# A decoder layer on eight cores: five engines get a new static order of their steps

## The edit

Every step becomes a function of its own for one sequence, one piece or one head, and each engine's list of calls is written anew; the work of each step stays the same. Norms get a semaphore for each of their steps, where they shared `ln_step` and `root_step`. Loads, the order on TensorE, ScalarE, VectorE and GpSimd all change. `up` waits for `xqT_ok` itself, since it may now precede `gate`; a grid piece of w_down waits for the same piece of w_gate to be out. Of the new lists, the parts at the start, at the end of the slots and in the last part are shown.

```diff
+            sp.dma_start(wqk[:], Wqk).then_inc(qk_in, 16)
             sp.dma_start(xT[:], xT_in).then_inc(qk_in, 16)
-            sp.dma_start(wqk[:], Wqk).then_inc(qk_in, 16)
+            sp.dma_start(raw[0][:], w_gate).then_inc(ffn_in[0], 16)
             sp.dma_start(wv[:], Wv).then_inc(v_in, 16)
-            for to, of in ((columns, columns_in), (xwkv, xWkv), (cT_both, ctxT_in)):
+            for to, of in ((columns, columns_in), (cT_both, ctxT_in), (xwkv, xWkv)):
                 sp.dma_start(to[:], of).then_inc(keys_in, 16)
             sp.dma_start(rows[:].rearrange("p r d -> p (r d)"), rows_in.partition_broadcast(N)).then_inc(x_in, 16)
             sp.dma_start(x_nat[:], x_own).then_inc(x_in, 16)
             sp.dma_start(wfc[:], Wfc).then_inc(late_in, 16)
-            sp.dma_start(raw[0][:], w_gate).then_inc(ffn_in[0], 16)
+            sp.dma_start(xwq[:], xWq).then_inc(cross_in, 16)
             sp.dma_start(bq_row[:], bq_in).then_inc(bq_read, 16)
-            sp.dma_start(xwq[:], xWq).then_inc(cross_in, 16)
+            load_scan(0)
             sp.dma_start(raw[1][:], w_up).then_inc(ffn_in[1], 16)
-            stack_keys(0, 0, 1)
-            sp.dma_start(xwo[:], xWo).then_inc(out_in, 16)
-            load_scan(0)
+            stack_keys(0, 0)
+            sp.dma_start(raw[2][:], w_down).then_inc(ffn_in[2], 16)
+            stack_keys(0, 1)
             stack_keys(0, 2)
             load_scan(1)
-            sp.dma_start(raw[2][:], w_down).then_inc(ffn_in[2], 16)
+            stack_keys(1, 0)
             load_scan(2)
-            stack_keys(1, 0, 1)
-            load_scan(3)
+            stack_keys(1, 1)
+            sp.dma_start(xwo[:], xWo).then_inc(out_in, 16)
             stack_keys(1, 2)
-            load_scan(4, 5, 6, 7, 8, 9, 10)
+            load_scan(3, 4, 9, 5, 6, 7, 8, 10)
...
+            queries(0)
+            values(0, 0)
+            turn_x1(1)
+            queries(1)
+            turn_queries(0, 0)
+            turn_queries(0, 1)
             scores(0)
-            queries(1)
             scores(1)
-
+            values(0, 1)
+            values(0, 2)
+            turn_queries(1, 0)
+            scores(2)
             turn_soft(0)
-            scores(2)
+            scores(3)
...
+            scores(14)
+            turn_soft(20)
+            turn_gate_up(0, 0)
+            turn_soft(21)
+            turn_gate_up(0, 1)
+            turn_soft(22)
+            heads_of(4)
+            scores(15)
             turn_heads(0)
-            heads_of(4)
-
-            scores(13)
-            turn_soft(22, 23)
+            turn_soft(23)
+            turn_soft(24)
+            turn_soft(25)
+            heads_of(5)
             turn_att(0)
-
-            scores(14)
-            turn_soft(24, 25)
+            turn_soft(26)
             project_att(0)
-            heads_of(5)
-
-            scores(15)
-            turn_soft(26, 27)
-
-            turn_soft(28, 29)
+            turn_soft(27)
+            turn_soft(28)
+            turn_soft(29)
+            heads_of(6)
+            turn_soft(30)
+            turn_soft(31)
             turn_gate_up(0, 2)
-            heads_of(6)
+            heads_of(7)
             turn_gate_up(1, 0)
-
-            turn_soft(30, 31)
-            turn_gate_up(1, 1, 2)
-            heads_of(7)
+            turn_heads(1)
+            turn_gate_up(1, 1)
+            turn_att(1)
+            turn_gate_up(1, 2)
+            turn_down(0)
+            project_att(1)
             turn_x2(0)
+            turn_down(1)
+            up(0, 0)
             gate(0, 0)
-            turn_heads(1)
-            up(0, 0)
-            turn_att(1)
             gate(0, 1)
-            project_att(1)
             up(0, 1)
-            turn_down(0, 1, 2)
-            turn_hidden(0, 0)
+            turn_down(2)
             turn_x2(1)
             keep_warm(2, bank[4])
             gate(1, 0)
             up(1, 0)
-            turn_hidden(0, 1)
             gate(1, 1)
             up(1, 1)
+            turn_hidden(0, 0)
+            turn_hidden(0, 1)
             down(0, *range(HT))
...
             nc.scalar.activation(silu_table[:, :], clampc[:, :], ACT.Silu)
-            weights_turned(14)
+            weights_turned(28)
+            weights_turned(29)
+            weights_turned(30)
+            weights_turned(31)
             gate_up_kept(0, 2)
+            heads_sum(1)
+            gate_up_kept(1, 0)
             x_magnitude(0)
-            gate_up_kept(1, 0)
-            weights_turned(15)
-            gate_up_kept(1, 1, 2)
+            gate_up_kept(1, 1)
+            att_turned(1)
+            gate_up_kept(1, 2)
+            down_kept(0)
             x2_turned(0)
-            heads_sum(1)
             silu(0, 0)
-            att_turned(1)
+            x_magnitude(1)
             silu(0, 1)
+            down_kept(1)
+            x2_turned(1)
+            down_kept(2)
             hidden_magnitude(0, 0)
-            down_kept(0)
-            down_kept(1)
-            down_kept(2)
-            x_magnitude(1)
+            hidden_magnitude(0, 1)
+            silu(1, 0)
+            silu(1, 1)
             hidden_turned(0, 0)
-            hidden_magnitude(0, 1)
-            x2_turned(1)
-            silu(1, 0)
             hidden_turned(0, 1)
-            silu(1, 1)
...
+            nc.vector.memset(warm[:], TINY).then_inc(warm_ok, 1)
+            scales_of(0, 0)
+            scales_of(0, 1)
+            self_keys()
+            scales_of(0, 2)
+            scales_of(0, 3)
+            self_masked()
+            self_maxima()
+            context_sum(0)
+            context_sum(1)
+            self_inverses()
+            hs_sum(0)
+            hs_statistics(0)
+            hs_moments(0)
+            hs_sum(1)
+            hs_statistics(1)
+            hs_moments(1)
+            keys_left(0, 0)
+            hs_normed(0)
+            hs_normed(1)
+            keys_left(0, 1)
+            scales_of(1, 0)
+            x1_sum(0)
+            x1_statistics(0)
+            x1_moments(0)
+            x1_sum(1)
+            x1_statistics(1)
+            mean_values()
+            x1_normed(0)
+            x1_moments(1)
+            scales_of(1, 1)
+            scales_of(1, 2)
+            scales_of(1, 3)
+            keys_left(1, 0)
+            keys_left(1, 1)
+            x1_normed(1)
+            queries_left(0)
+            queries_middle(0)
+            queries_low(0)
+            queries_kept(0, 0)
+            queries_left(1)
+            queries_middle(1)
             maxima(0)
+            queries_low(1)
             shifts(0)
-            slot(0)
-            queries_split(1)
-            slot(1)
-            slot(2)
-            scales_of(1, 0, 1, 2, 3)
-            slot(3)
-            slot(4)
-            slot(5)
-            scales_of(2, 0, 1, 2, 3)
-            slot(6)
-            slot(7)
-            slot(8)
+            maxima(1)
...
+            maxima(15)
+            heads_inverse(0)
+            clip(25)
+            shifts(15)
             heads_out(0)
-            slot(11)
-            slot(12)
+            replace_nan()
+            clip(26)
+            clip(27)
+            clip(28)
+            clip(29)
+            x2_sum(0)
+            x2_statistics(0)
             x2_moments(0)
-            slot(13)
+            clip(30)
+            clip(31)
             x2_normed(0)
-            slot(14)
-            quantize_x(0, 0, 1, 2, 3)
-            slot(15)
-            quantize_x(0, 6, 7)
+            quantize_x(0, 0)
+            quantize_x(0, 1)
+            quantize_x(0, 2)
+            quantize_x(0, 3)
+            heads_inverse(1)
+            heads_out(1)
+            quantize_x(0, 6)
+            quantize_x(0, 7)
+            x2_sum(1)
+            x2_statistics(1)
+            x2_moments(1)
+            x2_normed(1)
+            quantize_x(1, 0)
+            quantize_x(1, 1)
+            quantize_x(1, 2)
+            quantize_x(1, 3)
             hidden(0, 0)
-            heads_out(1)
-            quantize_hidden(0, 0, 0, 1, 2, 3)
-            x2_moments(1)
+            quantize_x(1, 6)
+            quantize_x(1, 7)
+            quantize_hidden(0, 0, 0)
             hidden(0, 1)
-            x2_normed(1)
-            quantize_x(1, 0, 1, 2, 3)
-            quantize_hidden(0, 0, 6, 7)
-            quantize_x(1, 6, 7)
-            quantize_hidden(0, 1, 0, 1, 2, 3, 6, 7)
+            quantize_hidden(0, 0, 1)
+            quantize_hidden(0, 1, 0)
+            quantize_hidden(0, 0, 2)
+            quantize_hidden(0, 1, 1)
+            quantize_hidden(0, 0, 3)
+            quantize_hidden(0, 1, 2)
+            quantize_hidden(0, 1, 3)
+            quantize_hidden(0, 0, 6)
+            quantize_hidden(0, 1, 6)
+            quantize_hidden(0, 0, 7)
             hidden(1, 0)
-            quantize_hidden(1, 0, 0, 1, 2, 3)
+            quantize_hidden(0, 1, 7)
...
+            weight_grid(0, 0)
+            weight_grid(0, 1)
+            weight_grid(0, 2)
+            weight_grid(0, 3)
```

(257 more changed lines are left out.)

669 lines of the change are left out of this document (347 added, 322 removed).

## The computation

```python
q, k, v = x @ Wq, x @ Wk, x @ Wv                      # one head of 256, causal
h = layer_norm(softmax(mask(q @ k.T / 16)) @ v + v, gamma, beta)
x = layernorm(x + h @ Wfc + bfc)
attn = softmax(clip(split(x @ xWq + bq) @ split(ctx @ xWk + bk).T / 4, -1e4, 1e4))   # 16 heads of 16
attn = where(any(isnan(attn)), 1 / 375, attn)          # over the whole batch
x = layernorm(x + merge(attn @ split(ctx @ xWv + bv)) @ xWo + bo)
gate, up = fp4(x) @ fp4(w_gate).T, fp4(x) @ fp4(w_up).T      # 704 wide
x = layernorm(x + fp4(silu(gate) * up) @ fp4(w_down).T)
# fp4: per block of 16: scale = max(max|x| / 6, 1e-12), then the nearest of 0, .5, 1, 1.5, 2, 3, 4, 6, with sign
```

## The kernel as it stood

| what | value |
|---|---|
| time, median of 3 runs | 159.98 us (158.97 to 161.85) |
| the profiled execution | 158.68 us; span of its slowest core 156.9 us |
| spans of the 8 cores | 151.0 to 156.9 us |
| busy: TensorE matmul, VectorE, GpSimd, ScalarE | 72%, 53%, 46%, 41% of the span |
| chain that ended last | TensorE 41%, VectorE 27%, ScalarE 12%, GpSimd 9%, issue 6%, DMA 3% |
| HBM read | 11.04 MB, 72 GB/s over the span |

### One profiled run, no edit

How to read it: one execution, slowest core, us unless ns; L and a number is a source line. 1 busy time by engine, 2 the same in 40 slices (tenths; PEclk the granted TensorE clock), 3 DMA queues, 4 the chain that set the end, 5 groups by cost and what they waited for, 6 DMA issues and landing times.

```text
span 156.9 us, 1925 instructions; the slowest of 8 cores (151.0 to 156.9 us)
## 1 busy us (share of the span) xinstructions
PE 113.4 (72%) x640; PEld 76.6 (49%) x640; DVE 83.3 (53%) x177; ACT 63.6 (41%) x142; POOL 72.7 (46%) x111
## 2 busy tenths in 40 slices
PE   6899899775477597985973586530687683799960
PEld 2496475543455575555543464320575342356540
DVE  1005866954399605199439247521920558708861
ACT  3013462635754604155743628440674244313210
POOL 7992365196099970000289962499510021210211
PEclk9999999995555555697899569965569999559996
DMA  5989789999997000189200000000000000000001
GB/s 164 232 172 268 287 124 115 247 285 257 119 203 152 5 4 0 36 259 370 119 4 0 0 0 0 4 0 0 0 0 0 0 4 2 0 0 0 0 17 42
DMA packets 5499, 13.69 MB, mean 87 GB/s; under 512 B 753, under 2 KB 2642, under 8 KB 5490
## 3 DMA queue, kind: packets, MB, share of 16 engines
q1 hardware_dynamic: 5490, 13.58, 36.4%
HBM read 11.04 MB, written 0.23 MB: 72 GB/s over the span
## 4 chain that ended last, share of the span: by engine, by line
PE 41%; DVE 27%; ACT 12%; POOL 9%; issue 6%; DMA 3%; POOLq 0%; SPq 0%; DVEq 0%; ACTq 0%
PE ps L296 30%; PE ps L299 11%; DVE ps L1057 5%; DVE clipped L1071 3%; DMA wqk<-in_Wqk 3%; DVE wsc L950 3%; ACT soft L804 2%; POOL wt L1284 2%; POOL wt L1287 2%; ACT prob L712 2%; ACT wdT L712 1%; POOL kparts L1253 1%; DVE raw L939 1%; DVE wsc L956 1%; DVE qslots L1041 1%
## 5 line engine op out<-in xcount | busy, mean ns | idle before, releaser
L299 PE MATMUL ps<-ident,clipped 112*125 112x112 f32 x96 | 20.3, 355 | 17.2 <-DVE clipped L1071 17.1
L299 PEld LDWEIGHTS ps<-ident,clipped 112*125 112x125 f32 x96 | 18.0, 261 | 21.4 <-issue 20.2
L804 ACT ACTIVATE soft<-ps,shift 112x376 f32<-112x376 f32 x32 | 16.7, 577 | 25.5 <-DVE shift L1064 25.5
L1057 DVE TENSOR_REDUCE ps<-ps 112x2 f32<-112x750 f32 x16 | 15.0, 938 | 16.4 <-PE ps L296 16.4
L712 ACT COPY prob<-ps 125x336 f32<-125x336 f32 x32 | 13.3, 447 | 15.7 <-PE ps L299 15.7
L1071 DVE TENSOR_SCALAR clipped<-soft 112x375 f32<-112x375 f32 x32 | 18.7, 595 | 0.0
L1281 POOL TENSOR_SCALAR wuT<-wuT 128x352 f32<-128x352 f32 x4 | 1.9, 479 | 20.1 <-ACT wuT L719 19.9
L296 PE MATMUL ps<-kst,qst 97*112 97x376 bf16 x32 | 9.9, 399 | 0.8 <-issue 0.8
L299 PE MATMUL ps<-ident,raw 128*128 128x128 f32 (+1 forms) x34 | 7.1, 342 | 4.0 <-ACT wgT L712 1.8
L296 PE MATMUL ps<-prob,vx 125*32 125x112 f32 x192 | 8.2, 319 | 1.6 <-ACT vx L712 1.6
L1262 POOL TENSOR_TENSOR wt<-raw,wsc 128x352 f32<-128x352 f32 x12 | 9.0, 786 | 0.1
(11 more groups left out here) (162 smaller groups left out, 243.6 us busy)
## 6 DMA issues: line engine op xcount, KB each, us to landing
scan<-in_scan SPq DMA_DIRECT2D x8, 500.5 KB, 6.1
kst<-kparts SPq DMA_DIRECT2D x12, 188.0 KB, 11.0
kparts<-in_scan SPq DMA_DIRECT2D x2, 500.5 KB, 5.8
raw<-in_w_gate SPq DMA_DIRECT2D x1, 704.0 KB, 11.2
raw<-in_w_up SPq DMA_DIRECT2D x1, 704.0 KB, 11.1
raw<-in_w_down SPq DMA_DIRECT2D x1, 704.0 KB, 12.7
cT<-in_ctxT SPq DMA_DIRECT2D x1, 562.5 KB, 8.7
wqk<-in_Wqk SPq DMA_DIRECT2D x1, 512.0 KB, 4.8
```

The lines of the kernel that those rows point to most:

```text
L299: return nc.tensor.transpose(o, i, idt)
L804: nc.scalar.activation(soft_of(g), score_bank(g)[0:N, 0:NKF], ACT.Exp, bias=shift[:, g:g + 1]).then_inc(exp_ok, 1)
L1057: nc.vector.tensor_reduce(pair[:, :, NKF], pair[:, :, 0:NK], X, ALU.max, negate=True).then_inc(sx_max, 1)
```

## A guess before measuring

No engine alone was taken as the bound, but the order in which five in-order engines wait for one another. Terms -6 -3 -3 +3 gave -9, of which 8 was kept: 152 us, range 145 to 160.

## On the chip

Faster: a run takes 26.7% less time than it did.

The changed kernel takes 118.2 us (median of 4 runs, 116.4 to 121.2) beside 159.7 us for the kernel before in the same comparison: a ratio of 0.733 with a 95% interval of 0.723 to 0.743. The profiled execution of the changed kernel took 116.4 us, and its slowest core spans 114.6 us.

The account below looks back on a forecast made before the run.

Parts of the forecast that it names:

- The wait for the root: At 98 to 112 us, first x2 norm's root waits on GpSimd behind last weights' passes; reordering takes 6 us off.
- The scales between the slots: On VectorE, reductions for the weights' scales, 4.5 us of the chain, move ahead of the slots or spread: 3 us off.
- Some waits come back elsewhere: Allowance on the summed gain of 9 us: only 8 of it is kept, as some waits return in other places.
- The tail: Second sequence's quantization, waiting behind ScalarE's copies of w_down (1.9 us of the chain), goes ahead of most: 3 us off.
- the start: w_gate's 704 KB load ahead of what attention reads, 3.7 us of transfer, partly hidden: 3 us on.
- The clock: TensorE's granted clock may stay as low as the 0.54 of 34 to 44 us; given no separate size.

Follow-up runs that it names:

- the changed kernel with old slots: The changed kernel with the 16 slots alone put back to the old order on TensorE, ScalarE and VectorE: 153.5 us.
- the kernel before with TensorE kept busy: The kernel before, with TensorE multiplying constants into free banks where it waited longest in the slots, early and late, about 15 us of it: 163.8 us.

## Afterwards

### Why the prediction was right in direction and wrong in size

The prediction was 152 us, range 145 to 160, from a sum of -6 -3 -3 +3; the kernel took 118.2 us instead of 159.7. The direction was right, the range far too high.

**The main cause** is the order inside the 16 slots, one for each pair of heads, on TensorE, ScalarE and VectorE together. With that order alone put back, the changed kernel took 153.5 us, so it carries 35.3 of the 41.5 us. The slots, from the first maxima to the last, shrank from 75.3 to 35.6 us on the slowest core, while the stretch ahead of them grew by 1.4 and the one behind them shrank by 4.0. VectorE's idle time in them fell from 34.3 to 3.9 us. Two chains run through the slots: attention's, held up by side steps that wait for another engine, and GpSimd's passes over the weights, held up by small feeding steps that stood late in the lists of ScalarE and VectorE. The feeding undone alone in the changed kernel costs 12.1 us (130.3), nearly all of it behind the slots (55.1 us for 43.4). The rest, some 23 us by subtraction, goes with the place of attention's steps and of TensorE's side work in the three lists, and wasn't split among them.

**The wait for the root, counted as 6 us.** The prediction took 6 us off for a norm that waited for its root on GpSimd, behind passes over w_down. The wait was real: 6.19 us on VectorE, behind passes of 3.60 and 3.53 us. But the prediction treated it as a fault in place, cured by moving the root among the passes and the norm behind the clips, VectorE's last steps of the slots. With the old order in the slots, moving the first sequence's x2 steps behind the clips gained 2.0 us: the slots shrank by 10.7, and the part behind them grew by 7.1. The passes were late because ScalarE's magnitudes were late (GpSimd idled 17.4 us for one of them), and the prediction never asked why GpSimd was still at w_down at 101 us.

**The scales between the slots, counted as 3 us.** The prediction took 3 us off for the reductions of the weights' scales on VectorE, 4.5 us of the chain. Of these, 1.50 us stand at 26.84 us, ahead of the slots. The term saw one of the many side steps that broke up the slots. It priced their busy time on the chain, and priced none of the waiting: before scores (6.43 and 3.99 us), before turned heads (5.06), before the sum for x2 (2.92). This is the step that failed: the sum took 6 and 3 us out of the slots, pieces of one chain, and the slots lost 39.7. The quantity to ask for was the length of a slot. Before, VectorE's maxima came 1.9 us apart where nothing stood between them (83.34 and 85.28 us) and 5.0 us apart on average; the change brings 35.6 / 15 = 2.4 us. The trace of before alone held this: VectorE, busy 41.0 of the 75.3 us, had 34 us there to lose.

**"Some waits come back elsewhere", 1 us kept back.** For single repairs that is what the runs show: with the old order in the slots, x2 moved behind the clips gave 2.0 us, the scores made ahead of TensorE's side work 4.0, and the scan sum, head sums and turned w_gate moved later 2.8. The first two shortened the slots by 11.5 and 8.0 us, but the stretch behind them grew by 8.1 and 1.7, as GpSimd's passes were still late; when these were fed early, that stretch fell by 7.3 us (50.1 to 42.8). For the whole change it is the wrong way round: together the new lists give 35.3 us. That the same delay sat in several lists at once, so that a repair in one gave back only part of the wait that it lifted, fits these runs, but was not tested for the last 17 us.

**The tail, counted as 3 us, and the start, +3.** The tail's term was for the second sequence's quantization, which waited behind ScalarE's copies of w_down. The stretch behind the last maxima gave 4.0 us, with more work in it than before (VectorE 29.43 us busy for 25.83); with the slots' order put back alone it was 40.5 us for 47.4, so the rest of the change gave 6.9 there. Which step of the last part did it was not tested. The start, with w_gate loaded first, cost 1.4 us, not 3: VectorE waited 7.8 us for w_gate, but before the change it stood idle at that place as well (10.36 us, for the self keys), and its wait for w_up was 1.1 us. Both terms were right in sign. That load of w_up now leads the chain of the changed kernel, 14.75 us of it; a start that loads it otherwise was not tried.

**The clock, left as a doubt.** TensorE's granted clock did not stay at 0.54; from 34 to 44 us it was 1.00. But raising it in the kernel before with matmuls on constants, from 0.52 to 0.84 between 34 and 66 us, gave 2.2 us, so by itself it is not the cause. What it adds in the new order was not measured. That the higher clock and the full TensorE go together agrees with the Trainium skill ("TensorE: Matmul & The Clock Gate", "What's actually happening"), which says that the clock gate opens with TensorE's activity.

### What to carry to other kernels

Where several engines run fixed lists, take the interval between two rounds of the loop where nothing stands in it, and compare it with the average; the difference times the number of rounds is about the most that a better order can give. Here it was 1.9 against 5.0 us, so 46 us over the 15 intervals, and the change took 39.7 us out, where pieces of one chain had added up to 9. It is a bound and no forecast, since the side work has to be done somewhere. Then look for the second chain: a small step that feeds a long queue on another engine (0.8 us on ScalarE, 17.4 us of waiting on GpSimd) belongs early in its list, however idle it makes the feeder look. And do not judge an order by repairing it one step at a time, since waits of 9 and 12 us lifted alone gave 2 and 3 us of time; look at which stretch became shorter and which longer, for a step that shortens the loop can be hidden by a second chain behind it.

### What the runs showed of the hardware that was not expected

A VectorE copy of 128 x 4 elements took 0.16 us in the changed kernel with old slots, 0.41 us in the kernel before, beside GpSimd's passes, and 6.71 us in the kernel before with TensorE kept busy (0.77 to 8.49 us over its cores). Timeline of that core, both engines:

```profile
76.59 2.72 POOL L1295 TENSOR_TENSOR wt<-wuT,wt 128x352 f32<-128x352 f32 x3
...
78.57 6.71 DVE L1095 COPY abias<-columns 128x4 f32<-128x4 f32 x1
79.27 3.01 POOL L1270 TENSOR_TENSOR wt<-raw,wsc 128x352 f32<-128x352 f32 x4
82.24 3.01 POOL L1270 TENSOR_TENSOR raw<-wt,wsc 128x352 f32<-128x352 f32 x4
...
85.46 0.94 DVE L1065 TENSOR_REDUCE ps<-ps 112x2 f32<-112x750 f32 x1
```

The copy ends at 85.28 us, with the last of GpSimd's passes at 85.25, and the next pair's maxima, at 85.46, wait behind it. On all five cores where it took 6.7 us or more, it ended within 0.03 us of the last of these passes; on the other three it took 0.77 to 0.98 us while the same passes ran. The Trainium skill ("SBUF — State Buffer", "SBUF: two separate sides") says that VectorE and GpSimd share one port pair under an exclusive lock, held for a whole instruction. The trace agrees that the copy waited for GpSimd, but it waited through eight back-to-back instructions of 0.75 us, not one. What decides whether a core pays this is not shown, as all eight cores run the same lists. It counts as busy time of VectorE, so no list of waits shows it: compare one small instruction's duration over the cores.
